# Sending the attention table by pairs of groups, and moving the table's remainders to VectorE

### What is the reference?

```python
h = take(weight.T, x)                       # (64, 128, 64)
h = h + attn(layernorm(h), Wq, Wk, Wv, Wo)  # per row of 128 tokens, 8 heads:
#   attn = sigmoid(q.k * 8); out = relu((attn @ v) @ Wo)
h = h + ffn(layernorm(h), ...)              # router: relu, softmax, top 2, softmax over the two
#   expert: relu(x@w1+b1), relu(.@w2+b2), .@w3+b3; the two outputs are weighted and summed
```

### What does the change do?

**Sending by pairs.** The semaphore of a whole unit (`sent_pool`) becomes four per `Gs` tile, one for each pair j of slices. GpSimd waits for a pair's evacuation only (`gs_act` for j = 0 and 2, `gs_dve` for j = 1 and 3) and then issues that pair's two transfers. ScalarE and VectorE, ahead of evacuating pair j of unit n, wait until pair j of unit n - 2 has landed, and no longer for the whole unit. TensorE's first contraction of a group waits for the four pairs of the group's last two units.

**Remainders on VectorE.** GpSimd's `cut` goes, with the waits on `r2_ok` that its `normalise` had; VectorE calls its own `cut(i + 3)` between `one_hot_ids(i + 3)` and `result(s)`.

```diff
-        sent_pool = [sem(f"sent_pool{i}") for i in range(GS_RING)]
+        sent = [[sem(f"sent{i}{j}") for j in range(4)] for i in range(GS_RING)]
...
-        def send_unit(eng, n, mine, done):
+        def send_unit(eng, n, mine):
+
             half = n // 2
-            eng.wait_ge(gs_act, 2 * n + 2)
-            eng.wait_ge(gs_dve, 2 * n + 2)
...
             for m in mine:
+                j = m // 2
+                if m % 2 == 0 or m == mine[0]:
+                    eng.wait_ge(gs_dve if j % 2 else gs_act, 2 * n + j // 2 + 1)
                 first = home(n % 2, m)
                 eng.dma_start(G2[half % G2_RING][first:first + 4 * (CG - 1) + 1:4, :, :],
-                              Gs[n % GS_RING][:, m, :]).then_inc(done[n % GS_RING], 16)
-
-        def unit_sent(eng, n):
-            eng.wait_ge(sent_pool[n % GS_RING], 16 * POOL_DMAS * (n // GS_RING + 1))
+                              Gs[n % GS_RING][:, m, :]).then_inc(sent[n % GS_RING][j], 16)
+
+        def pair_sent(eng, n, j):
+
+            eng.wait_ge(sent[n % GS_RING][j], 32 * (n // GS_RING + 1))
...
-            def cut(i):
-
-                h = table_of(i)
-                if i - 3 >= LAG:
-                    pool.wait_ge(gp_ready, i - 2 - LAG)
-                else:
-                    pool.wait_ge(ln_pool, 2 * (i - 1))
-                pool.wait_ge(h_ps, i)
-                pool.wait_ge(r2_ok, i)
-                pool.tensor_tensor(r1[:], h, upper(h), ALU.subtract).then_inc(r1_ok, 1)
-                pool.wait_ge(r1_ok, i + 1)
-                pool.tensor_tensor(r2[i % 2][:], r1[:], upper(r1[:]), ALU.subtract).then_inc(r2_ok, 1)
-
             def normalise(i):
 
                 pool.wait_ge(ln_dve, 4 * i + 3)
-                if i >= 1:
-                    pool.wait_ge(r2_ok, min(i + 2, STEPS))
...
-                if i + 3 < STEPS:
-                    cut(i + 3)
...
             for n in range(UNITS):
-                if n >= GS_RING:
-                    unit_sent(act, n - GS_RING)
                 for j in (0, 2):
+                    if n >= GS_RING:
+                        pair_sent(act, n - GS_RING, j)
                     act.wait_ge(g_ps, 4 * n + j + 1)
...
-                    for n in range(UPF * fg, UPF * (fg + 1)):
-                        unit_sent(pe, n)
+                    for n in range(UPF * (fg + 1) - GS_RING, UPF * (fg + 1)):
+                        for pair in range(4):
+                            pair_sent(pe, n, pair)
...
-                if n >= GS_RING:
-                    unit_sent(dve, n - GS_RING)
                 for j in (1, 3):
+                    if n >= GS_RING:
+                        pair_sent(dve, n - GS_RING, j)
                     dve.wait_ge(g_ps, 4 * n + j + 1)
...
                 if i + 3 < STEPS:
                     one_hot_ids(i + 3)
+                    cut(i + 3)
```

More of the change, by code:

```diff
@@ L363, in _ @@
             for n in range(UNITS):
-                send_unit(pool, n, range(POOL_DMAS), sent_pool)
+                send_unit(pool, n, range(POOL_DMAS))
             pool.wait_ge(o_ps, NF * 4)
```

### What does the profiler show before the change?

How to read it: one execution, slowest core, us unless ns; L and a number is a source line. 1 busy time by engine, 2 the same in 40 slices (tenths; PEclk the granted TensorE clock), 3 DMA queues, 4 the chain that set the end, 5 groups by cost and what they waited for, 6 DMA issues and landing times.

```text
span 321.1 us, 4579 instructions
## 1 busy us (share of the span) xinstructions
PE 236.6 (74%) x1636; PEld 121.9 (38%) x1636; DVE 197.5 (61%) x426; ACT 126.8 (39%) x240; POOL 142.5 (44%) x179
## 2 busy tenths in 40 slices
PE   0999328286995996936934627679897999899983
PEld 0665108284653763612334515133333343132221
DVE  5025997465575675540456696596888796854442
ACT  1255474245454464310202230615353536454440
POOL 3002642989869789770024427260819042110110
PEclk9999755957897897995955655698999999999998
DMA  7137030677775777771000007590758483947931
GB/s 169 41 107 91 2 70 6 180 206 200 208 191 156 198 191 185 198 202 60 0 2 0 2 3 176 119 194 1 160 122 174 105 190 91 207 95 155 195 81 33
DMA packets 32808, 38.23 MB, mean 119 GB/s; under 512 B 22481, under 2 KB 23697, under 8 KB 32785
## 3 DMA queue, kind: packets, MB, share of 16 engines
q1 hardware_dynamic: 20784, 20.31, 29.1%
q0 software_dynamic: 10336, 17.05, 19.9%
q10 hardware_dynamic: 1664, 0.58, 0.9%
HBM read 18.18 MB, written 2.83 MB: 65 GB/s over the span
## 4 chain that ended last, share of the span: by engine, by line
PE 40%; DVE 22%; POOL 13%; DMA 11%; issue 6%; ACT 6%; SPq 0%; ACTq 0%; POOLq 0%; DVEq 0%
POOL G L231 11%; PE PS L679 7%; DMA G<-Gs 7%; PE PS L804 5%; PE PS L775 5%; PE PS L791 5%; PE PS L717 4%; PE PS L661 4%; ACT H L502 3%; DVE ex L1052 3%; DVE lead L1050 3%; DMA VOr<-vo_scratch 3%; DVE AH L896 2%; POOL st L394 2%; PE PS L690 2%
## 5 line engine op out<-in xcount | busy, mean ns | idle before, releaser
L231 POOL DMA_DIRECT2D G<-Gs x128 | 76.3, 604 | 17.2 <-DVE Gs L967 8.9
L661 PE MATMUL PS<-AH,BD 128*128 128x256 f32 x256 | 40.8, 324 | 16.0 <-ACT Gs L487 9.1
L679 PE MATMUL PS<-G,cnt 128*64 128x512 f32 x128 | 37.8, 719 | 14.9 <-DMA G<-Gs 14.9
L661 PEld LDWEIGHTS PS<-AH,BD 128*128 128x128 f32 x256 | 38.2, 229 | 19.3 <-issue 11.6
L1029 DVE SCALAR_TENSOR_TENSOR H2g<-PS,nb_s,WB 128x1024 f32<-128x1024 f32 x24 | 30.7, 1280 | 14.8 <-PE PS L791 14.8
L502 ACT ACTIVATE H<-PS,b_s 128x512 f32<-128x512 f32 x48 | 30.3, 681 | 18.7 <-PE PS L775 18.7
L967 DVE COPY Gs<-PS 128x512 f32<-128x512 f32 x32 | 21.1, 688 | 24.7 <-DMA G<-Gs 18.2
L791 PE MATMUL PS<-H,W2s 64*64 64x512 f32 x192 | 27.9, 651 | 7.9 <-ACT H L502 7.9
L935 DVE SCALAR_TENSOR_TENSOR Htab<-PS,table 128x128 f32<-128x128 f32 x64 | 16.9, 383 | 26.0 <-PE PS L690 26.0
L487 ACT ACTIVATE Gs<-PS 128x512 f32<-128x512 f32 x32 | 17.7, 595 | 36.0 <-DMA G<-Gs 27.3
L392 POOL TENSOR_SCALAR st<-st 128x8 f32<-128x8 f32 x8 | 2.8, 355 | 62.0 <-DVE st L1012 62.0
(11 more groups left out here) (112 smaller groups left out, 353.7 us busy)
## 6 DMA issues: line engine op xcount, KB each, us to landing
G<-Gs POOLq DMA_DIRECT2D x128, 128.0 KB, 3.7
WB<-gate_scratch SPq DMA_DIRECT2D x16, 768.0 KB, 8.4
xb<-ids_scratch SPq DMA_DIRECT2D x8, 256.0 KB, 5.9
h_out<-Y SPq DMA_DIRECT2D x8, 256.0 KB, 6.9
VOr<-vo_scratch SPq DMA_DIRECT2D x2, 512.0 KB, 6.8
GG<-gate_scratch SPq DMA_DIRECT2D x64, 12.0 KB
vo_scratch<-VOs SPq DMA_DIRECT2D x1, 512.0 KB, 2.9
wqt_s<-wqt SPq DMA_DIRECT2D x1, 256.0 KB, 6.6
```

The lines of the kernel that those rows point to most:

```text
L231: eng.dma_start(G2[half % G2_RING][first:first + 4 * (CG - 1) + 1:4, :, :], Gs[n % GS_RING][:, m, :]).then_inc(done[n % GS_RING], 16)
L661: ins = pe.matmul(o, BD[n % BD_RING][:, part, gl].rearrange("p c f -> p (c f)"), AH[:, r * UG + gl, :], start=(part == 0), stop=(part == 1))
L679: ins = pe.matmul(PS[u * NB:(u + 1) * NB, B_O + m % 2, :], cnt[:, k, :], G2[(2 * fg + k) % G2_RING][:, f:f + 2, :].rearrange("p f a -> p ( ...
```

### What were the times without the change?

| what | value |
|---|---|
| runs of the kernel | 321.88, 325.05, 325.62 us; median 325.05 us |
| the profiled execution | 322.91 us |
| its span, first to last instruction | 321.1 us |
| busy: TensorE, VectorE, ScalarE, GpSimd | 236.6, 197.5, 126.8, 142.5 us |
| mean granted clock of TensorE | 0.842 of full speed |

### What happened to the run time?

New time over old: 0.963, so faster.

The changed kernel takes 310.97 us (median of four runs, 309.63 to 314.06) against 323.47 us of the kernel before (four runs): a ratio of 0.963, 95% interval 0.952 to 0.974. Its profiled execution took 311.87 us with a span of 310.1; the forecast for that one was 312.2 and 310.4. Some executions of most kernels here lie more than 1.5% above the fastest of the same kernel; the ratios leave these out, the medians do not.

A forecast was written before the change was run, and what follows sets the result against it. GpSimd's issuing of 128 transfers was taken to bound attention, pipeline steps the expert stage. Gains of 7.5 and 3.2 sum to 10.7 us: 325.05 - 10.7 = 314.3 us median, 312.2 profiled; range 308.5 to 321.5.

The forecast's parts named there:

- Start: Attention stage: GpSimd's first transfer goes once the first pair is evacuated, at 52.05 instead of 54.75, 2.7 us sooner.
- C(7): Attention stage: start of TensorE's contraction that waits for unit 7's landing, forecast at 97.3 us.
- C(15): Attention stage: start of the last group's first contraction, forecast 139.5 to 140.3 instead of 147.22; gain taken as 7.5 us.
- The chain that is late next: Attention stage: units 8 and 12 wait for four contractions to free G2 tiles; 18.0 us from contraction to transfers.
- T(12): Attention stage: start of unit 12's transfers, forecast at 115.3 us, 18.0 after C(7).
- the first rival: Attention stage: GpSimd issues without a break, landing time not growing; gain 13.0 us, total 308.8 us, chance 0.13.
- `ex`: Expert stage: this VectorE instruction stops waiting for GpSimd's subtraction, 1.78 to 0.21 us, saving 1.57 in five steps.
- `lead`: Expert stage: this VectorE instruction, held by GpSimd, gets 0.96 to 1.05 us shorter early on; nothing gained in steps 3 and 4.
- `variance(4)`: Expert stage: this VectorE instruction starts 4.3 us sooner from the stage's own savings if TensorE keeps its clock, 2.6 without.
- Steps 3 and 4: Expert stage: with the remainders on VectorE these pipeline steps grow from 15.4 to 15.9 us, +0.5 each.
- the third rival: Expert stage: cut paid on VectorE, steps 0 to 2 gain nothing, TensorE's clock falls later; 319.5 us, chance 0.17.
- Slow TensorE clock in attention: Attention stage: evacuating in pairs splits TensorE's work into bursts and keeps it at 1.2 GHz; 332.7 us, chance 0.06.

The follow-up runs named there:

- short cuts: The changed kernel with VectorE's two subtractions of cuts 3 to 7 done on 8 of 512 columns only; span 301.5 us in one run.
- later contractions alone: The changed kernel with a group's four contractions placed two each after the third and fourth unit of the next group; 312.46 us, ratio 0.971.

### Why was the prediction right?

The median, 310.97, lies 3.3 us below the forecast of 314.3; but the kernel before has a median of 323.47 with its fourth run, and 12.5 us of gain stand against 10.7 forecast.

- *Start.* Forecast 52.05, measured 52.59. The set-up itself came 0.46 us later (first evacuation 51.34 instead of 50.88). The step held.
- *Groups.* C(3) forecast 75.4, measured 76.45; C(7) 97.3, measured 96.31; C(15) 139.5 to 140.3, measured 138.95. The gain in attention was 8.3 us for 7.5. The idle time between transfers was to fall to about 6 and fell to 5.4. Two of the signs of being wrong came true in small: a transfer was issued in 0.610 us for 0.604, which is 0.8 us over 128, and landed in 4.0 us in the median for 3.7.
- *The chain that is late next.* This step was wrong in its place. I took C(7) to T(12) as 18.0 us, from rows in which the first contraction ran 3.68. That contraction now waited for nothing and took 1.94; unit 12 began 109.74 - 96.31 = 13.4 us after it instead of 16.0, and its transfers followed without a wait. Instead units 14 and 15 waited 2.90 behind the contraction of unit 11's landing (119.33 with a stand of 4.53, 3.68 long, then unit 14 at 123.59), where I had put 0.90. Unit 12's transfers began at about 113.2, from the run at 94.32, for the 115.3 forecast. The two errors of 2 us nearly cancel in C(15), and that is luck.
- *What lies below that.* Unbroken issue, the first rival, was priced at 13.0 us of gain. Two kernels issued their last 64 and 30 transfers without a break and gained 8.2 and 8.8. Neither is the rival whole, as 2.5 and 3.4 us of pauses were left ahead of those runs; but the rival was wrong in taking landing as fixed: from the start of the last issue to C(15) it was 7.5 and 6.6 us in them, for its 5.4. The phrase "no growth of landing time" rested on 20 transfers; over 30 and 64 of them it grew.
- *Sending and freeing.* I did not cost the two halves apart. The first carries nearly all of it, though freeing alone would bring 3.5 us.
- *`ex`.* Forecast -1.57 in five steps: right to the hundredth, and shown in reverse.
- *`lead`.* Forecast -0.96 to -1.05 in steps 0 to 2. In steps 0 and 1 it fell to 0.45; in step 2 it took 1.16, since that step now meets GpSimd's subtraction on GP, as steps 3 and 4 did.
- *`variance(4)`.* Forecast -4.3 with the clock kept, measured -4.2: pass 2 has its second layer at 1.09, not 1.91, and the group behind it at 1.13, not 1.96.
- *Steps 3 and 4.* Forecast 15.9 each, measured 15.75 and 16.55. The cut's price of 2.1 us is at the upper end of what short cuts gave back (1.5 to 2.1); the clock that fell in pass 4 was in the third rival, which held for one of its two passes and not for steps 0 to 2. Expert stage: -2.7 for -3.2.
- *Slow TensorE clock in attention.* The granted clock from 54 to 139 us is 0.84, as before, so this did not happen.

One thing that I could not name stays open: the pause behind the 60th transfer, 2.58 before and 0.69 in the change. It stands in ten of the fourteen profiles (0.3 to 2.6 us), and not in those of pairs alone, sending by units, freeing by units and later contractions alone.

### What carries over to other kernels?

When one engine issues many transfers one after another, let each wait for its own part of the data and no more; here most of the gain was in the sending half, and it ended where landing began to take longer, so watch the time to landing beside the pauses of the issuer. An instruction that is far slower in some instances than in others, and ends with one of another engine, is waiting for that engine though no semaphore says so; moving the other engine's work even onto the waiting engine can pay. Before you call work free because its pass is no shorter without it, look for a wait that has come in its place.

### What did the runs show of the hardware?

- Subtractions of GpSimd that nobody reads lengthened five passes by 9.8 us, most of it through VectorE's instruction of 48 elements beside them (5 x 1.57).
- From issue to landing a transfer of 128 KB within SBUF took 3.7 us in the median before, and 5.9 at the end of a run of 64 that GpSimd issued 0.6 us apart, with the DMA engines busy for 0.83 of the time.
- The same stand of 1.82 us of TensorE was followed by the lower clock in one pass and not in the other; pass 4 took 16.55 us in one execution of the change and 17.40 in another, and 15.74 where Gs is freed by units, with the same code there. So a forecast can only give such a pass a range, here 15.7 to 17.4 us.
